# LoRA products on 192 columns, five tanh copies, and moved pieces in the front, the first step and the last one, of an attention-and-FFN layer kernel

## The chip, the cores and the metric

One NeuronCore of a Trainium2 chip runs the kernel. The metric is the device time of one execution in microseconds; lower is better. TensorE (PE) multiplies matrices and writes to PSUM, VectorE (DVE) and ScalarE (ACT) read PSUM and SBUF, GpSimd (POOL) works on SBUF alone, and SyncE (SP) issues the DMAs. Each engine works through its own instructions in program order; semaphores order the engines among each other.

## The reference

One layer over x of shape (4, 1024, 256), all in float32:

```
xn = layernorm(x)
attn:  dxa = shifted(xn) - xn;  xm = xn + dxa * miu_x
       lora_h = tanh(xm @ A_lora)              # 256 -> 5 mixes x 32
       miu_f  = lambda_f + lora_h[f] @ B_lora[f];  in_f = xn + dxa * miu_f      # f = W, K, V, R, G
       k, v, r = in_K @ Wk.T, in_V @ Wv.T, in_R @ Wr.T;  g = silu(in_G @ Wg.T)
       w = td_miu + tanh(in_W @ td_A) @ td_B;  decay = exp(-exp(w))
       y  = RWKV-6 scan over the 1024 tokens, state S of 64 x 64 for each of 4 heads, bonus u
       attn = (groupnorm(y) * g) @ Wo.T
ffn:   fp4_linear(silu(fp4_linear(xn, w_gate)) * fp4_linear(xn, w_up), w_down)  # 256 -> 704 -> 256
       # fp4_linear rounds both operands to a 4-bit grid, in blocks of 16 with a scale each
out  = x + attn + ffn
```

## The kernel before

The 1024 tokens of the 4 rows are worked through in 8 steps (chunks) of 128 tokens, all 4 rows of the batch at once. In each step the scan is done as a tree of 7 levels over the chunk (`level`), plus a state that is carried to the next step. The program is written out by hand, engine by engine: for each step a `front` and then the `levels`, and after the last step a `finish`. What stands in what order on an engine is what the code says; nothing is scheduled.

The work of a step is spread over two: `front(step)` holds the layernorm's products, LoRA, mixes and projections of `step`, and between them what is left of the step before (`prev`): its recurrence, y's groupnorm, output projection, and half of its FFN. `levels(step)` holds the tree of `step` and the first half of its FFN. Step 0's front has no `prev` (`tail=False`); there the FFN weights are rounded, transposed and copied instead. The fronts of steps 1 to 7 are called fronts 1 to 7 here.

The FFN works on 4 batch rows (`b` = 0 to 3) of 128 tokens, each in two halves of the hidden width, so 8 units (`u` = 0 to 7). One unit is 12 products on TensorE (L350, gate and up), a silu on ScalarE (L738), a multiplication on VectorE (`ffn_product`, L1039). Then for each row: `ffn_scale` (L1046 maxima, L1048 reciprocal, L941 normalise), an abs on ScalarE (L746), `ffn_round` (L945 and L947), `scale_hidden` on GpSimd (L1344), `hidden_transposes` on TensorE into PSUM's `ft` (L376), `hidden` on ScalarE (L764, L765: copies `ft` out), `down` on TensorE into `dn`, a part of `ft` (L383), and `add_down` on VectorE (L1073). Row b's transposes wait until `add_down` of row b-1 has read `dn`, as they share `ft` with it.

What else the steps below name, in the order in which it runs in a front:
- `y_bonus` (L1141, VectorE) takes y out of PSUM and is the first VectorE operation of a front; `shift_mix` (L1011) makes xm. The k-v products (L492, TensorE) update the state, which `add_state` (L1173) adds up.
- LoRA: L501, four 128x512 products of xm with `walora`, whose 256 columns are two tiles, [W K V R] and [G G R V]. The two tanh (L808 over both tiles, L809 a copy of W and K to the other lanes) write `lh`, with three tiles of 4 x 32 lanes. The mixes (L330) multiply 32 lanes of `lh` with `wblora`; `LORA_AT` and `MIX_AT` say which lanes hold which mix, as a mix's two column halves are taken from different lanes.
- `stream` (L1024, VectorE) turns each mix into dxa * miu, and GpSimd's `add_x` (L1331 and L1333 for W's two halves, L1338 for the others) adds xn. `wtda` products (L525), K's projection (L341), `wtdb` products (L538) and others follow on TensorE.
- `y_stats` (L1149 and seven small operations, L966 to L975, on `gns`) makes the groupnorm's moments; GpSimd then does a power (L1354) and two passes over yy (L1355, L1360), and TensorE transposes yy (L441). `affine` (ScalarE, L776), `gated` (VectorE, L1156) and the output projection (L449) come later.
- `head_stats(step+1)` does the next chunk's layernorm moments on VectorE (L990, then the same L966 to L975 on `lns`), `head_rstd` their power and product on GpSimd (L1312, L1314), `head_norm` and `head_round` the rounding of xn for the FFN (L932 to L947 on `xv`). `decay_tree` (L1080) makes the tree's decays.

In step 0, the w_gate and w_up transposes run in the front and the w_down ones (`weight_transposes(GU_GROUPS)` and `(GU_GROUPS + 1)`, L433 at the end of `levels`) between the last level and the recurrence; `weight_copy` (L725 to L728) takes each group out of `ft`.

SyncE first loads x of step 0, then the constants by 20 DMAs, then the FFN weights.

## Time and profile before

| | |
|---|---|
| time, median of 3 runs | 741.96 us (741.83 to 742.58) |
| time of the profiled execution | 742.02 us |
| its span | 740.2 us |
| busy: TensorE, VectorE, ScalarE, GpSimd | 640.9 (87%), 571.4 (77%), 309.1 (42%), 265.3 (36%) us |
| mean granted TensorE clock | 0.954 |

The span runs from the first to the last instruction; what lies around it is 1.8 us. A busy share is an average over the whole span, so it doesn't tell which engine is waited for in a given stretch; the timeline does, as it shows after each row how long the engine was idle before it and what it waited for. The granted clock is a share of 2.4 GHz: 1.00 is that, 0.50 is 1.2 GHz.

### The profile page before, as it was taken

The numbers are of one execution on the slowest core, as the hardware profiler recorded it, in microseconds if no ns is written. First come the engines' busy times: TensorE is split into PE (matmuls) and PEld (weight loads), VectorE is DVE, ScalarE is ACT, GpSimd is POOL, SyncE is SP. The second block draws the span as 40 slices with busy tenths as digits, with TensorE's granted clock in tenths as the row PEclk, the third lists the DMA queues.
The fourth block names the chain that finished last, engine by engine and source line by source line (L and its number), as shares of the span: only waits on it lengthen the run. The fifth ranks groups of instructions, "written<-read, shape, count | busy, mean of one in ns | idle before, by whom it ended". The sixth has DMA issues, their size and how long they took to land. (4 is left out here: it accounts for less than half of the span.)

```text
span 740.2 us, 16483 instructions
## 1 busy us (share of the span) xinstructions
PE 640.9 (87%) x7002; PEld 472.6 (64%) x7002; DVE 571.4 (77%) x919; ACT 309.1 (42%) x554; POOL 265.3 (36%) x160
## 2 busy tenths in 40 slices
PE   0468568999989998999989998999899998999776
PEld 0124557577856686568846686568757785568664
DVE  1479875987889789887889788887888775977733
ACT  1214263352726344442727254443626263522412
POOL 2154123730363315531264216431273124441320
PEclk9969898999999999999999999999999998999989
DMA  6300000000000000010000100000000000000000
GB/s 194 128 0 1 2 2 1 1 28 19 16 0 1 30 31 1 1 29 31 2 0 1 31 31 1 1 28 32 2 0 1 2 31 1 1 0 32 1 1 28
DMA packets 14088, 13.80 MB, mean 19 GB/s; under 512 B 2048, under 2 KB 13760, under 8 KB 14016
## 3 DMA queue, kind: packets, MB, share of 16 engines
q1 hardware_dynamic: 14016, 12.76, 5.2%
q8 instruction: 55, 0.90, 0.5%
q14 instruction: 17, 0.14, 0.1%
HBM read 8.56 MB, written 4.19 MB: 17 GB/s over the span
## 5 line engine op out<-in xcount | busy, mean ns | idle before, releaser
L1338 POOL TENSOR_TENSOR xx<-xx,xnt 128x1024 f32<-128x1024 f32 x32 | 80.0, 2499 | 87.0 <-DVE xx L1024 87.0
L383 PE MATMUL ft<-wdn,raw 128*128 128x256 f32 (+1 forms) x384 | 99.2, 401 | 3.6 <-ACT raw L765 3.6
L1344 POOL TENSOR_TENSOR raw<-hv,hsc 128x704 f32<-128x704 f32 x32 | 44.4, 1387 | 151.1 <-DVE hv L947 151.1
L350 PE MATMUL gu<-wgu_hi,xqt_hi 128*128 128x352 f32 x256 | 92.9, 363 | 5.7 <-DVE hv L1039 5.7
L341 PE MATMUL pair<-xx,wproj 128*128 128x512 f32 x192 | 88.7, 612 | 2.9 <-POOL xx L1338 2.9
L383 PEld LDWEIGHTS ft<-wdn,raw 128*128 128x128 f32 (+1 forms) x384 | 70.7, 195 | 28.1 <-issue 15.9
L350 PE MATMUL gu<-wgu_hi,xqt_lo 128*128 128x352 f32 x256 | 83.6, 327 | 0.0
L350 PE MATMUL gu<-wgu_lo,xqt_hi 128*128 128x352 f32 x256 | 83.5, 326 | 0.0
L1096 DVE TENSOR_TENSOR rk_all<-rk_all,dt 128x1024 f32<-128x1024 f32 x48 | 58.8, 1226 | 23.4 <-PE pair L419 23.1
L738 ACT ACTIVATE sg<-gu 128x352 f32<-128x352 f32 x64 | 29.7, 464 | 98.9 <-PE gu L350 97.4
L341 PEld LDWEIGHTS pair<-xx,wproj 128*128 128x128 f32 x192 | 36.6, 196 | 50.3 <-issue 50.3
L1039 DVE TENSOR_TENSOR hv<-gu,sg 128x352 f32<-128x352 f32 x64 | 33.3, 520 | 41.5 <-ACT sg L738 31.8
L419 PE MATMUL pair<-rk_all 64*64 64x32 f32 x3072 | 55.3, 222 | 10.8 <-DVE rk_all L1096 10.2
L1024 DVE SCALAR_TENSOR_TENSOR xx<-pair,vec,dxt 128x512 f32<-128x512 f32 x80 | 55.4, 742 | 10.8 <-PE pair L330 10.8
L419 PEld LDWEIGHTS pair<-rk_all 64*64 64x64 f32 x3072 | 50.1, 136 | 21.0 <-DVE rk_all L1096 11.4
L350 PEld LDWEIGHTS gu<-wgu_hi,xqt_hi 128*128 128x128 f32 x256 | 48.9, 191 | 15.3 <-issue 7.3
L764 ACT COPY raw<-ft 128x640 f32<-128x640 f32 x32 | 22.2, 693 | 85.6 <-PE ft L376 85.6
L376 PE MATMUL ft<-consts,raw 128*128 128x128 f32 x192 | 32.7, 315 | 28.3 <-DVE xl L1073 20.1
L350 PEld LDWEIGHTS gu<-wgu_lo,xqt_hi 128*128 128x128 f32 x256 | 49.1, 192 | 1.7 <-issue 1.7
L350 PEld LDWEIGHTS gu<-wgu_hi,xqt_lo 128*128 128x128 f32 x256 | 48.9, 191 | 0.0
L1407 POOL TENSOR_TENSOR raw<-vv,bon 128x1024 f32<-128x1024 f32 x8 | 15.2, 1903 | 92.3 <-DVE rk_all L1096 92.3
L945 DVE SCALAR_TENSOR_TENSOR hv<-hmg,hv 128x704 f32<-128x704 bf16 x32 | 33.9, 1058 | 16.8 <-ACT hmg L746 16.8
(147 smaller groups left out, 1288.3 us busy)
## 6 DMA issues: line engine op xcount, KB each, us to landing
xl<-in_x SPq DMA_DIRECT2D x8, 512.0 KB, 3.7
out<-raw SPq DMA_DIRECT2D x8, 512.0 KB, 2.8
raw<-in_w_gu SPq DMA_DIRECT2D x1, 1408.0 KB, 9.9
wproj<-in_w_proj SPq DMA_DIRECT2D x1, 1280.0 KB, 6.8
raw<-in_w_dn SPq DMA_DIRECT2D x1, 704.0 KB, 10.0
wblora<-in_b_lora SPq DMA_DIRECT2D x10, 32.0 KB, 1.7
walora<-in_w_lora SPq DMA_DIRECT2D x1, 160.0 KB, 3.0
wtdb<-in_td_b SPq DMA_DIRECT2D x2, 64.0 KB, 2.2
```

The costliest lines, as they stand in the source:

```text
L341: mm = pe.matmul(to[:, h * N:(h + 1) * N], wproj[:, w, k, h * P:(h + 1) * P], xx[:, f, k, :], start=(k == 0), stop=(k == HALVES - 1))
L350: mm = pe.matmul(gu[:, part * 512:part * 512 + HI], xs[:, k, b * L:(b + 1) * L], ws[:, k, c0:c0 + HI], start=(n == 0), stop=(n == len(term ...
L376: tr = pe.transpose(ft[0:w, t * P:(t + 1) * P], hx[:, b % 2, t * P:t * P + w], ident_sb)
L383: mm = pe.matmul(dn, hxt[0:w, t, :], wdn[0:w, t, :], start=(t == 0), stop=(t == KT - 1))
L419: mm = pe.matmul(to[half, c0:c0 + HS // 2].rearrange("p (n m) -> p n m", m=m), kk[rows, hb, half], odd, start=True, stop=True)
L738: act.activation(sg[:, u % 2, :], gu[:, 0:HI], ACT.Silu).then_inc(s_sg, 1)
L945: v.scalar_tensor_tensor(blocks, binade, FLAT, blocks, ALU.max, ALU.add).then_inc(dve_own, dve_did.one())
L1024: ins = v.scalar_tensor_tensor(xx[:, f, h, :], src[:, h * N:(h + 1) * N], lam, dxt[:, h, :], ALU.add, ALU.mult)
L1039: v.tensor_tensor(hidden_blocks(u), blocked(gu[:, 512:512 + HI]), blocked(sg[:, u % 2, :]), ALU.mult).then_inc(s_hm, 1)
L1096: v.tensor_tensor(odd_even, odd_even, bcast(over, m), ALU.mult).then_inc(s_up, 1)
L1338: pool.tensor_tensor(x3, x3, xnt0, ALU.add).then_inc(s_xx, 1)
L1344: pool.tensor_tensor(blocked(hx[:, b % 2, :]), row_blocks(b), bcast(hsc[:, b % 2, 0, :], BLOCK), ALU.mult).then_inc(s_hx, 1)
```

## The change

The core of the diff (left out: names only, `weight_binades` standing in for the tile `wmg`, which is dropped and whose values lie in `sg` now, and `ffn_row`, which is spelled out):

```diff
-LORA_AT = [[W_MIX, K_MIX, V_MIX, R_MIX], [G_MIX, G_MIX, R_MIX, V_MIX]]
-MIX_AT = {W_MIX: [(0, 0), (2, 2)], K_MIX: [(0, 1), (2, 3)], V_MIX: [(0, 2), (1, 3)], R_MIX: [(0, 3), (1, 2)], G_MIX: [(1, 0), (1, 1)]}
+LORA_AT = [[W_MIX, K_MIX, V_MIX, R_MIX], [G_MIX, G_MIX], [V_MIX, R_MIX, W_MIX, K_MIX]]
+MIX_AT = {W_MIX: [(0, 0), (2, 2)], K_MIX: [(0, 1), (2, 3)], V_MIX: [(0, 2), (2, 0)], R_MIX: [(0, 3), (2, 1)], G_MIX: [(1, 0), (1, 1)]}
...
-            for g in range(1, 4):
-                f = LORA_AT[1][g]
-                sp.dma_start(walora[:, :, P + R_LORA * g:P + R_LORA * (g + 1)],
-                             w_lora.rearrange("(h p) c -> p h c", p=P)[:, :, R_LORA * f:R_LORA * (f + 1)]).then_inc(s_const, 16)
-            for t in range(2):
-                for g in range(4):
-                    sp.dma_start(wblora[R_LORA * g:R_LORA * (g + 1), t, :], b_lora[LORA_AT[t][g]]).then_inc(s_const, 16)
-            for f, g in ((W_MIX, 2), (K_MIX, 3)):
-                sp.dma_start(wblora[R_LORA * g:R_LORA * (g + 1), 2, :], b_lora[f]).then_inc(s_const, 16)
+            sp.dma_start(walora[:, :, P + R_LORA:P + HS],
+                         w_lora.rearrange("(h p) c -> p h c", p=P)[:, :, R_LORA * G_MIX:R_LORA * (G_MIX + 1)]).then_inc(s_const, 16)
+            for t, mixes in enumerate(LORA_AT):
+                for g, f in enumerate(mixes):
...
@@ TensorE, front @@
                     mm.then_inc(s_kv, 1)
-                    hidden_transposes(prev, 1)
 
                 if tail:
                     pe.wait_ge(s_y, through(prev))
                 pe.wait_ge(s_xm, through(step))
-                for t in range(2):
-                    for k in range(HALVES):
-                        mm = pe.matmul(pair[0][:, t * N:(t + 1) * N], walora[:, k, t * P:(t + 1) * P], xmt[:, k, :],
+                for k in range(HALVES):
+                    pe.matmul(pair[0][:, 0:N], walora[:, k, 0:P], xmt[:, k, :], start=(k == 0), stop=(k == HALVES - 1))
+                for k in range(HALVES):
+                    for th in range(2):
+                        mm = pe.matmul(pair[0][th * HS:(th + 1) * HS, N:N + N // 2], walora[:, k, P:P + HS], xmt[:, k, th * N // 2:(th + 1) * N // 2],
                                        start=(k == 0), stop=(k == HALVES - 1))
                 mm.then_inc(s_lora, 1)
                 if tail:
                     gate_up(prev, 5)
+                    hidden_transposes(prev, 1)
                 pe.wait_ge(s_lh, through(step))
                 if tail:
...
@@ TensorE, finish @@
                 hidden_transposes(step, 0)
                 gate_up(step, 4)
                 down(step, 0)
+                gate_up(step, 5)
                 hidden_transposes(step, 1)
-                down(step, 1)
-                gate_up(step, 5)
                 gate_up(step, 6)
                 gate_up(step, 7)
+                down(step, 1)
+                y_transposes(step)
                 hidden_transposes(step, 2)
-                y_transposes(step)
                 down(step, 2)
                 hidden_transposes(step, 3)
                 output_projection(step)
...
@@ TensorE, levels @@
                     down(step - 1, 3)
+                else:
+                    weight_transposes(GU_GROUPS)
                 level(step, 3)
                 gate_up(step, 1)
                 level(step, 4)
+                if not tail:
+                    weight_transposes(GU_GROUPS + 1)
                 gate_up(step, 2)
                 level(step, 5)
                 gate(step, 3)
                 level(step, 6)
                 up(3)
                 if not tail:
-                    weight_transposes(GU_GROUPS)
-                    weight_transposes(GU_GROUPS + 1)
                     pe.wait_ge(s_wev, len(weight_groups))
 
             pe.wait_ge(s_const, 16 * CONST_LOADS)
...
@@ ScalarE, front @@
                     silu(prev, 4)
-                    hidden(prev, 1)
                 if not tail:
                     weight_abs(0)
                     weight_abs(1)
                 act.wait_ge(s_lora, through(step))
                 if later(step):
                     act.wait_ge(s_miu, before(step, 5))
-                act.activation(lh[:, 0:2], both(pair[0][:]), ACT.Tanh).then_inc(act_own, act_did.one())
-                act.activation(lh[HS:P, 2], pair[0][0:HS, 0:N], ACT.Tanh).then_inc(s_lh, 1)
+                act.activation(lh[:, 0], pair[0][:, 0:N], ACT.Tanh).then_inc(act_own, act_did.one())
+                act.activation(lh[HS:P, 2], pair[0][0:HS, 0:N], ACT.Tanh).then_inc(act_own, act_did.one())
+                act.activation(lh[0:HS, 2], pair[0][HS:P, 0:N], ACT.Tanh).then_inc(act_own, act_did.one())
+                act.activation(lh[0:HS, 1, 0:N // 2], pair[0][0:HS, N:N + N // 2], ACT.Tanh).then_inc(act_own, act_did.one())
+                act.activation(lh[0:HS, 1, N // 2:N], pair[0][HS:P, N:N + N // 2], ACT.Tanh).then_inc(s_lh, 1)
                 if tail:
                     silu(prev, 5)
+                    hidden(prev, 1)
                 act.wait_ge(s_tda, through(step))
                 if later(step):
                     act.wait_ge(s_wmm, before(step))
...
@@ ScalarE, finish and levels @@
                 hidden(step, 0)
                 silu(step, 4)
+                silu(step, 5)
                 hidden(step, 1)
-                silu(step, 5)
+                silu(step, 6)
                 hidden_abs(step, 2)
-                silu(step, 6)
                 silu(step, 7)
                 hidden_abs(step, 3)
+                affine(step)
                 hidden(step, 2)
-                affine(step)
                 hidden(step, 3)
 
             def levels(step, more=True, tail=True):
                 silu(step, 0)
+                if not tail:
+                    weight_copy(GU_GROUPS)
                 silu(step, 1)
                 keep_block(step, 4)
+                if not tail:
+                    weight_copy(GU_GROUPS + 1)
                 silu(step, 2)
...
-                if not tail:
-                    weight_copy(GU_GROUPS)
-                    weight_copy(GU_GROUPS + 1)
...
@@ VectorE, front @@
                 shift_mix(step)
-                y_stats(prev)
                 ffn_product(prev, 4)
                 add_down(prev, 0)
+                y_stats(prev)
                 add_state(prev)
...
@@ VectorE, finish @@
                 y_bonus(step)
+                ffn_product(step, 4)
                 y_stats(step)
-                ffn_product(step, 4)
                 add_down(step, 0)
                 ffn_product(step, 5)
+                ffn_scale(step, 2)
+                ffn_product(step, 6)
+                ffn_round(step, 2)
+                ffn_product(step, 7)
                 add_down(step, 1)
-                ffn_scale(step, 2)
-                ffn_round(step, 2)
-                ffn_row(step, 3)
+                ffn_scale(step, 3)
                 gated(step)
+                ffn_round(step, 3)
                 add_down(step, 2)
                 add_attention(step)
                 add_down(step, 3)
...
@@ GpSimd, front @@
                 add_x(step, K_MIX, 1)
+                scale_hidden(prev, 2)
                 add_x(step, V_MIX, 2)
-                scale_hidden(prev, 2)
                 add_x(step, R_MIX, 3)
```

What it does to the order, at three places. A row is an instruction with its line, what it writes and reads, the size of its output and, where equal ones follow each other, their count.

TensorE in front 1, from row 0's down products over the k-v products to the `wtda` products; the products between LoRA and the mixes are FFN unit 5 (four sets of three). First the kernel before:

```order
L383 MATMUL ft<-wdn,raw 128x256 x6
L492 MATMUL pair<-vv,ktok 64x64 x16
L376 MATMUL ft<-consts,raw 128x128 x5
L376 MATMUL ft<-consts,raw 64x128
L501 MATMUL pair<-xmt,walora 128x512 x4
L350 MATMUL gu<-wgu_hi,xqt_hi 128x352
L350 MATMUL gu<-wgu_lo,xqt_hi 128x352
L350 MATMUL gu<-wgu_hi,xqt_lo 128x352
...
L330 MATMUL pair<-lh,wblora 128x512 x4
L383 MATMUL ft<-wdn,raw 128x256 x6
L525 MATMUL pair<-xx,wtda 64x256 x4
```

And the changed kernel:

```order
L381 MATMUL ft<-wdn,raw 128x256 x6
L490 MATMUL pair<-vv,ktok 64x64 x16
L497 MATMUL pair<-xmt,walora 128x512 x2
L500 MATMUL pair<-xmt,walora 64x256 x4
L348 MATMUL gu<-wgu_hi,xqt_hi 128x352
L348 MATMUL gu<-wgu_lo,xqt_hi 128x352
L348 MATMUL gu<-wgu_hi,xqt_lo 128x352
...
L374 MATMUL ft<-consts,raw 128x128 x5
L374 MATMUL ft<-consts,raw 64x128
L328 MATMUL pair<-lh,wblora 128x512 x4
L381 MATMUL ft<-wdn,raw 128x256 x6
L525 MATMUL pair<-xx,wtda 64x256 x4
```

LoRA's products (two of 128 columns and four of 64 columns on half the tokens each) follow the k-v products at once, and row 1's six transposes into `ft` stand behind unit 5.

VectorE in front 1, from `shift_mix` on; `gns` is y's groupnorm, `hv` the FFN's product and `xl` the sum that `add_down` writes. Before:

```order
L1011 SCALAR_TENSOR_TENSOR xmt<-dxt,vec,xnt 128x512 x2
L1149 BN_STATS gnst<-yy 128x6 x16
L966 TENSOR_TENSOR gns<-gnst 128x16
...
L975 TENSOR_SCALAR gns<-gns 128x16
L1039 TENSOR_TENSOR hv<-gu,sg 128x22x16
L1073 TENSOR_TENSOR xl<-ft,xl 128x256
L1173 TENSOR_TENSOR state<-pair,state 64x8x64 x2
L990 BN_STATS lnst<-xl 128x6 x4
```

And changed:

```order
L1017 SCALAR_TENSOR_TENSOR xmt<-dxt,vec,xnt 128x512 x2
L1045 TENSOR_TENSOR hv<-gu,sg 128x22x16
L1073 TENSOR_TENSOR xl<-ft,xl 128x256
L1149 BN_STATS gnst<-yy 128x6 x16
L972 TENSOR_TENSOR gns<-gnst 128x16
...
L981 TENSOR_SCALAR gns<-gns 128x16
L1173 TENSOR_TENSOR state<-pair,state 64x8x64 x2
L996 BN_STATS lnst<-xl 128x6 x4
```

Unit 4's product and `add_down(0)` stand ahead of y's moments now.

TensorE in the levels of step 0, without the FFN's products; L419 and L417 are a level's products, L433 and L431 the transposes of w_down into `ft`, L461 and L459 the first of the recurrence. Before:

```order
L419 MATMUL pair<-rk_all 64x32 x64
...
L419 MATMUL pair<-rk_all 64x32 x32
...
L419 MATMUL pair<-rk_all 64x32 x32
...
L402 MATMUL pair<-rk_all 128x64
L409 MATMUL pair<-rk_all 64x64 x15
...
L433 MATMUL ft<-consts,raw 128x128 x10
L433 MATMUL ft<-consts,raw 64x128 x2
L461 MATMUL pair<-state,rk_all 64x128 x16
```

And changed:

```order
L417 MATMUL pair<-rk_all 64x32 x32
L431 MATMUL ft<-consts,raw 128x128 x8
L417 MATMUL pair<-rk_all 64x32 x32
...
L417 MATMUL pair<-rk_all 64x32 x32
L431 MATMUL ft<-consts,raw 128x128 x2
L431 MATMUL ft<-consts,raw 64x128 x2
...
L417 MATMUL pair<-rk_all 64x32 x32
...
L400 MATMUL pair<-rk_all 128x64
L407 MATMUL pair<-rk_all 64x64 x15
...
L459 MATMUL pair<-state,rk_all 64x128 x16
```

The two groups of transposes stand behind levels 2 and 4, and the recurrence follows the last FFN product of the levels.

## Rows read from the trace of the kernel before

**Rows 1.** Timeline of TensorE, front 2: start, us, operation, count [idle before, releaser].

```profile
202.17 2.95 PE L383 MATMUL ft<-wdn,raw 128*128 128x256 f32 x12
...
208.56 1.51 PE L376 MATMUL ft<-consts,raw 128*128 128x128 f32 x6 [2.36 <-DVE xl L1073]
209.86 4.56 PE L501 MATMUL pair<-xmt,walora 128*128 128x512 f32 x8
...
220.33 1.08 PE L525 MATMUL pair<-xx,wtda 128*64 128x256 f32 x8
...
229.91 0.87 PE L376 MATMUL ft<-consts,raw 128*128 128x128 f32 x6 [1.16 <-POOL raw L1344]
```

**Rows 2.** Stretches of fronts 1 and 2: length, engines' busy us (instructions), clock, DMA.

```profile
127.90:131.30 3.40, 3.36 (x13) 1.96 (x14) 3.30 (x7) 0.85 (x2) 3.40 (x2) 1.00 0.00 0
208.40:211.80 3.40, 3.24 (x9) 2.21 (x10) 3.30 (x8) 0.85 (x2) 3.40 (x2) 0.50 0.01 2
```

**Rows 3.** Timeline of VectorE, front 2.

```profile
201.71 1.22 DVE L1141 TENSOR_TENSOR yy<-pair,raw 128x1024 f32<-128x1024 f32 x1
...
204.39 2.11 DVE L1149 BATCH_NORM_STATS2 gnst<-yy 128x6 f32<-128x64 f32 x16
...
212.68 1.80 DVE L970 TENSOR_SCALAR lns<-lns 128x4 f32<-128x4 f32 x1
...
225.64 2.75 DVE L947 SCALAR_TENSOR_TENSOR hv<-hmg,hv 128x704 f32<-128x704 bf16 x1
```

**Rows 4.** Timeline of TensorE, ends of steps 0 and 1, fronts 1 and 7.

```profile
102.42 0.40 PE L402 MATMUL pair<-rk_all 64*128 64x64 f32 x2 [0.23 <-issue]
...
109.10 0.82 PE L433 MATMUL ft<-consts,raw 128*128 128x128 f32 x4 [3.62 <-ACT wdn L725]
...
147.71 0.87 PE L376 MATMUL ft<-consts,raw 128*128 128x128 f32 x6 [1.15 <-POOL raw L1344]
...
191.62 0.40 PE L402 MATMUL pair<-rk_all 64*128 64x64 f32 x2 [0.23 <-ACT near L684]
...
641.49 0.87 PE L376 MATMUL ft<-consts,raw 128*128 128x128 f32 x6 [1.16 <-POOL raw L1344]
```

**Rows 5.** Timeline of VectorE, the starts of fronts 1 and 7.

```profile
121.09 1.22 DVE L1141 TENSOR_TENSOR yy<-pair,raw 128x1024 f32<-128x1024 f32 x1
...
611.87 1.22 DVE L1141 TENSOR_TENSOR yy<-pair,raw 128x1024 f32<-128x1024 f32 x1
```

**Rows 6.** Timeline of ScalarE, front 2: the two tanh.

```profile
214.46 1.03 ACT L808 ACTIVATE lh<-pair 128x1024 f32<-128x1024 f32 x1 [3.51 <-PE pair L501]
215.51 0.59 ACT L809 ACTIVATE lh<-pair 64x512 f32<-64x512 f32 x1
```

**Rows 7.** Timeline of GpSimd, front 2.

```profile
207.70 2.91 POOL L1354 TENSOR_TENSOR gns<-gns,expo 128x16 f32<-128x16 f32 x1 [4.44 <-DVE gns L975]
...
212.55 1.90 POOL L1360 TENSOR_TENSOR yy<-yy,gns 128x1024 f32<-128x1024 f32 x1
215.03 1.01 POOL L1312 TENSOR_TENSOR lns<-lns,expo 128x4 f32<-128x4 f32 x1 [0.57 <-DVE lns L975]
...
218.30 1.18 POOL L1331 TENSOR_TENSOR xx<-xx,xnt 128x512 f32<-128x512 f32 x1 [1.98 <-DVE xx L1024]
...
220.57 2.17 POOL L1338 TENSOR_TENSOR xx<-xx,xnt 128x1024 f32<-128x1024 f32 x1
...
228.47 1.38 POOL L1344 TENSOR_TENSOR raw<-hv,hsc 128x704 f32<-128x704 f32 x1 [0.83 <-DVE hv L947]
```

**Rows 8.** Timeline of SyncE's DMA issues at the start.

```profile
2.71 1.49 SPq L278 DMA_DIRECT2D walora<-in_w_lora  x3
```

**Rows 9.** The tail as one stretch, columns as in rows 2.

```profile
697.44:736.49 39.05, 27.52 (x115) 22.14 (x114) 16.58 (x35) 6.63 (x13) 9.44 (x5) 0.83 0.00 0
```

**Rows 10.** Timeline of TensorE in the tail: row 2's down products.

```profile
724.35 4.45 PE L383 MATMUL ft<-wdn,raw 128*128 128x256 f32 x12 [2.69 <-ACT raw L765]
```

More of the change, by code:

```diff
@@ L125, in build @@
         wproj = sb("wproj", [P, 5, HALVES, C])
-        walora = sb("walora", [P, HALVES, 2 * P])
+        walora = sb("walora", [P, HALVES, P + HS])
         wblora = sb("wblora", [P, 3, C])
@@ L176, in build @@
         hmg = sb("hmg", [P, I], BF16)
-        wmg = sb("wmg", [P, 2, PIECE], BF16)
         hsc = sb("hsc", [P, 2, 2, 2 * NB])
@@ L225, in build @@
         out_v = out.rearrange("b (c t) k -> c t b k", t=L)
-        CONST_LOADS = 20
+        CONST_LOADS = 18
         weight_groups = []
@@ L751, in weight_abs @@
                     act.wait_ge(s_wq, n - 1)
-                act.activation(blocked(wmg[:, n % 2]), weight_values(n), ACT.Abs, scale=HALF_STEP).then_inc(s_wabs, 1)
+                act.activation(weight_binades(n), weight_values(n), ACT.Abs, scale=HALF_STEP).then_inc(s_wabs, 1)
             def head_abs(step):
@@ L960, in weight_round @@
                 v.wait_ge(s_wabs, n + 1)
-                round_to_grid(weight_values(n), blocked(wmg[:, n % 2])).then_inc(s_wq, 1)
+                round_to_grid(weight_values(n), weight_binades(n)).then_inc(s_wq, 1)
             def combine(st, o, count, eps, sign=1):
@@ L1060, in ffn_round @@
                 round_to_grid(row_blocks(b), blocked(hmg[:])).then_inc(s_hqn, 1)
-            def ffn_row(step, b):
-                ffn_product(step, 2 * b)
-                ffn_product(step, 2 * b + 1)
-                ffn_scale(step, b)
-                ffn_round(step, b)
             def add_down(step, b):
```

3 lines of the change are left out of this document (added).

## Prediction

> **What bounds the kernel now.** I read the table of busy shares first (TensorE works most, in every slice but the first and the last few), then the timeline of one middle front engine by engine, then the same stretch in the first and the last front, then the two ends of the program. A step lasts 82 us and TensorE is nearly gapless in it, so a gain can only come from three things: its few idle stretches, the half clock that follows some of them, and the ends of the program, where there is little else to run.
>
> In the middle front [rows 1] TensorE has two idle stretches. Ahead of the transposes L376 at 208.56 it sits 2.36 us, released by VectorE's L1073, which is add_down(0). Ahead of the same transposes at 229.91 it sits 1.16 us, released by GpSimd's L1344, scale_hidden(2). Behind the first one the granted clock is 0.50 for 3.4 us, and the LoRA products L501 run in it; in front 1 the same stretch ran at 1.00 [rows 2]. What the half clock costs can be read without a model: from y_bonus (L1141) to the transposes of row 2 it is 229.91 - 201.71 = 28.20 us here [rows 1, 3] and 147.71 - 121.09 = 26.62 us in front 1 [rows 4, 5]. So 1.58 us, in each of the five fronts 2 to 6.
>
> **Front, first stretch.** With row 1's transposes gone from ahead of LoRA, LoRA needs only shift_mix, which is ready. It can start when the k-v products end, at 208.56 - 2.36 = 206.20 [rows 1]. Two 128-wide products are left, at most half of 4.56 us; the four 64x256 ones have the form of L525, four in 1.08 us [rows 1]. LoRA ends at 206.20 + 2.28 + 1.08 = 209.6 at the latest. Then come five tanh in place of two. The old pair took 1.03 + 0.59 [rows 6]; a half of 512 columns is 0.59, so five are 2.9 us if none is dearer, 3.4 if the 128x512 one costs like 128x1024. The 256-column ones have no row of their own; between nothing and 0.59 I take 0.4. So lh is ready at 212.2 to 213.0 instead of 216.10, the W and K mixes about 1.1 later. TensorE's cover for the tanh, unit 5's products and row 1's transposes, is some 2.8 us, so little idles there.
>
> But the W stream does not start then. VectorE now does ffn_product(4) and add_down(0) ahead of y_stats. Add_down(0) waits for the down product that ends at 202.17 + 2.95 = 205.12 [rows 1], so y_stats starts at about 205.5 instead of 204.39, 1.1 later [rows 3]. Its result starts GpSimd's power and two passes over yy: 207.70 becomes 208.8, and the second pass ends at 212.55 + 1.90 + 1.1 = 215.55 [rows 7]. VectorE can't run past that. Of the next step's layernorm, L970 with four columns a lane took 1.80 us and ended at 214.48, where GpSimd's L1360 ended (214.45) [rows 3, 7]: it was held for the whole pass. So the layernorm's last small ops end at about 216.05, ffn_product(5) and W's stream follow at 216.5; GpSimd, in order, does head_rstd (L1312 started 0.58 after L1360's end, and is done 1.28 later with the small multiply) until 217.4. The add on W's first half (L1331) starts at 217.45 instead of 218.30 [rows 7]. Of some four microseconds that TensorE saves ahead of it, 0.85 arrive: the yy passes are late next, and TensorE idles between down(1) and W's half, 1.7 to 2.7 us.
>
> The Trainium skill ("SBUF — State Buffer", section "SBUF: two separate sides") says of VectorE and GpSimd that a pair of SBUF ports is shared and that this "is an **exclusive lock**, not a bandwidth split". This trace agrees, with the 1.80 us above. By sharing, the layernorm would slip in beside the passes, head_rstd would follow them at 215.6 and the add on W start at about 216.9: 0.5 us more in each of six fronts, 708 by the sum below.
>
> **Front, second stretch.** From the end of the add on K (220.57 + 2.17 = 222.74) to the end of y's transposes (229.91 - 1.16 = 228.75) TensorE and ScalarE take 6.01 us [rows 1, 7]; that stays. The K add now ends at 221.9, so y's transposes end at 227.9. Row 2's input: before, L947 of its rounding was held 2.75 us [rows 3] by the add on V, and scale_hidden(2) came after it, at 228.47 [rows 7]. Now GpSimd waits for the rounding and adds V later, so nothing holds it: normalise ends 0.75 behind the K add (222.65), V's stream 1.40, two roundings 0.9 each, scale_hidden(2) from 225.9 to 227.3. Row 2's transposes start at 227.95 and the 1.16 us are gone. V is not wanted by TensorE for seven microseconds more; the add's new place holds head_norm's last op about 1 us, which decay_tree's own wait covers. From y_bonus the transposes come at 26.24: fronts 2 to 6 gain 1.96, front 1 gains 0.38.
>
> Does the half clock come back behind the new idle stretch? It came after 2.36 us in five fronts, not after a similar one in front 1. Bounds: nothing, or the old 1.58 us. Much of what would run slow there waits for GpSimd's adds anyway, so I take 0.5: fronts 2 to 6 gain **1.45 each, 7.3**; front 1 loses **0.1**. The bounds are 0.4 to 2.0 each.
>
> Front 7 has no next layernorm, so neither lock nor head_rstd. Before, it was 641.49 - 611.87 = 29.62 us to row 2's transposes [rows 4, 5]. The yy passes end 13.85 after y_bonus, both adds on W and that on K take 4.5 more, and the 6.01 us follow: 24.4. I take **5.0** (3.5 to 5.3).
>
> **From step 0 to step 1.** Before, TensorE finished step 0's levels and then had both w_down transposes between it and the recurrence, with 3.62 us of waiting in front of the second [rows 4] and the half clock behind. From the last level's first product (L402) to y_bonus it is 121.09 - 102.42 = 18.67 us there and 201.71 - 191.62 = 10.09 us a step later, where there are no such transposes [rows 3, 4, 5]. All other work between the two is the same. Now the transposes stand behind levels 2 and 4, where TensorE waits for VectorE, and their copies where ScalarE waits for a gate. **8.6** (8.9 to 7.0: if neither place has cover, two groups of 0.82 us [rows 4] cost about 1.6).
>
> **Start.** Two of three small walora loads fall away ahead of everything: 3 issues took 1.49 us [rows 8]; **1.0** (0.5 to 1.0). In front 0 nothing covers the longer tanh chain (+0.9 to 1.3) and LoRA saves 0.7 to 1.2: I take **+0.4** (0 to +1.0). The other moves there (binades in sg instead of wmg, same sizes) cost nothing.
>
> **Tail.** From 697.44 to 736.49 TensorE is busy 27.52 of 39.05 us, so idle 11.5 [rows 9]; six rows in it are longer than the same products at full clock by 5.6 us together (724.35: 4.45 [rows 10] against 2.95 [rows 1]). That leaves 21.9 us of work. In the new order unit 5 runs at once. The idle stretches then are: 0.8 for add_down(0) behind y_stats, 0.65 for ffn_product(6), 3.9 for ScalarE's hidden(2), which stands behind hidden_abs(3) and the affine, 0.6 for scale_hidden(3); 6 us in all. The 3.9 can bring one half-clock stretch, 1.7. 21.9 + 6 + 1.7 = 29.6: **9.5** (11.3 without the clock; 7.0 if the power op, below, is in the way).
>
> **Sum.** 1.0 - 0.4 + 8.6 - 0.1 + 7.3 + 5.0 + 9.5 = 30.9 us. The profiled execution took 742.02 (span 740.2), 0.06 over the median of the runs, so the same base: **711 us**.
>
> **Rivals.** *The fronts give nothing* (the half clock returns each time and lands on K's projection, or the yy passes slip further): fronts 1 to 6 at zero, 718.2. For it: the idle stretch only moves. Against it: the 1.16 us go in any case. *GpSimd's power op holds VectorE in the tail*: L1354 runs 2.91 us [rows 7]; no row here has a held op under it. If it holds, row 2's normalise waits for the pass behind it too, and the tail keeps 2.4 more: 713.4. *The boundary gains nothing*, as another wait takes the place of the two transposes: 719.6; against it, the same work runs in 10.09 us one step later. *W's stream comes with the mixes*, at 214 instead of 216.5 (VectorE and GpSimd both free): another 2.5 us in six fronts, 696; against it stand L970's 1.80 us and GpSimd's order. *Slower*: the half clock stays on in each front. 31 us over seven fronts are 4.4 each, which at half speed are 8.9 us more of it than the 3.4 of [rows 2]. From about 12 us a front it decides; nothing in the trace is near.
>
> **Chances.** The forecast 0.70 (704.5 to 717), no gain in the fronts 0.13, the power op 0.08, the boundary 0.03, early W 0.03, half clock 0.03 (of it a third within 0.2%, about what a measurement of this kernel can tell from no change). Faster 0.97, same 0.01, slower 0.02. The ends of all terms added are 704.6 and 723.6; leaving out 2 in 10, the range is 704 to 719.
>
> **What would show it.** Right: LoRA starts without idle behind the k-v products, at 1.00; a wait of 2 to 3 us on L1331's counterpart ahead of wtda's products; row 2's transposes without idle; 10.1 us from the last level to y_bonus in step 0; a tail 9 to 10 us shorter with its longest wait ahead of down(2). Wrong: a half clock longer than 3.4 us in the fronts, W's stream well ahead of the end of the yy passes, or a new TensorE wait in levels of step 0.

## The result, and the profile after

The changed kernel takes 720.95 us (median of 4 runs, 718.67 to 721.89) against 742.18 for the kernel before in the same series: a ratio of 0.9704, interval 0.9678 to 0.9730. It is faster by 21 us. The forecast was 711.0, its range 704 to 719, so the time lies 2 us outside. The profiled execution has a span of 719.6 us, where the one before had 740.2.

Where the 20.6 us between the two spans come from is read off one instruction, y_bonus on VectorE (L1141), which ends every step. This is VectorE's timeline after, with the first, second, seventh and last of its eight rows; [rows 3, 5] hold the same ones of before, but for the last, which started at 695.16.

```profile
113.15 1.22 DVE L1141 TENSOR_TENSOR yy<-pair,raw 128x1024 f32<-128x1024 f32 x1
...
195.53 1.22 DVE L1141 TENSOR_TENSOR yy<-pair,raw 128x1024 f32<-128x1024 f32 x1
...
605.67 1.22 DVE L1141 TENSOR_TENSOR yy<-pair,raw 128x1024 f32<-128x1024 f32 x1
...
683.35 1.22 DVE L1141 TENSOR_TENSOR yy<-pair,raw 128x1024 f32<-128x1024 f32 x1
```

| stretch | forecast | measured | from the rows |
|---|---|---|---|
| start, step 0 and the boundary, up to the first y_bonus | -9.2 | -7.94 | 113.15 - 121.09 |
| front 1 | +0.1 | +1.76 | 82.38 - 80.62 |
| fronts 2 to 6 | -7.3 | -0.02 | 410.14 - 410.16 |
| front 7 | -5.0 | -5.61 | 77.68 - 83.29 |
| tail, last y_bonus to the end | -9.5 | -8.8 | 36.25 - 45.04 |

The two ends and front 7 came nearly as forecast. Fronts 2 to 6 gave nothing at all, and front 1 lost 1.76 us. The timeline of TensorE in front 2 after the change, from down(1) to row 2's transposes, shows why ([rows 1] are those of before):

```profile
206.91 3.05 PE L381 MATMUL ft<-wdn,raw 128*128 128x256 f32 x12
212.16 0.65 PE L525 MATMUL pair<-xx,wtda 128*64 128x256 f32 x4 [2.20 <-POOL xx L1334]
213.39 1.12 PE L525 MATMUL pair<-xx,wtda 128*64 128x256 f32 x4 [0.58 <-POOL xx L1336]
214.45 2.07 PE L328 MATMUL pair<-lh,wblora 32*128 32x512 f32 x4
216.45 5.30 PE L339 MATMUL pair<-xx,wproj 128*128 128x512 f32 x8
221.68 1.14 PE L538 MATMUL pair<-tdh,wtdb 64*128 64x256 f32 x8
222.85 1.09 PE L439 MATMUL pair<-consts,yy 128*128 128x128 f32 x8
223.78 0.82 PE L374 MATMUL ft<-consts,raw 128*128 128x128 f32 x6
```

The wait of 1.16 us ahead of row 2's transposes, L376 in [rows 1], is gone: L374 has none. Yet they start 223.78 - 195.53 = 28.25 us behind y_bonus, and before it was 28.20. What grew stands in between: V's mix (L328) takes 2.07 us and K's projection (L339) 5.30, with no wait between them. The next view is the same stretch cut into windows (length, then busy us of TensorE, its weight loads, VectorE, ScalarE and GpSimd with counts, granted clock, DMA share, GB/s):

```profile
208.80:212.20 3.40, 1.20 (x7) 0.46 (x5) 3.33 (x7) 0.00 (x0) 3.02 (x5) 1.00 0.00 0
212.60:216.00 3.40, 2.82 (x11) 0.83 (x8) 3.33 (x5) 0.38 (x1) 2.77 (x2) 0.54 0.00 0
216.00:219.40 3.40, 3.40 (x6) 1.40 (x5) 2.92 (x5) 0.79 (x1) 0.00 (x0) 0.50 0.00 0
219.60:223.00 3.40, 3.36 (x14) 1.42 (x13) 3.30 (x5) 1.20 (x2) 3.22 (x2) 0.99 0.00 0
```

From the second of the two idle stretches (2.20 and 0.58 us) on, the clock is at its lower level, 1.2 GHz, for 6.8 us; before, it was there for 3.4 us [rows 2]. Front 1, which ran at 1.00 before, has it too. At the full clock K's projection took 3.67 us, as TensorE's timeline of before shows in front 2:

```profile
222.89 3.67 PE L341 MATMUL pair<-xx,wproj 128*128 128x512 f32 x8 [0.42 <-POOL xx L1338]
```

So it is 1.63 us longer here. It also starts later, as the W products and V's mix ahead of it are slow too: 216.45 - 195.53 = 20.92 us behind y_bonus, where in the first experiment below, at the full clock, it starts at 20.00. That makes 0.92 + 1.63 = 2.55 us of TensorE's path. (V's mix alone is 0.94 us longer than the 1.13 of full clock, but 0.42 of that would be waiting for GpSimd's add on K anyway, as the row above shows.)

GpSimd's timeline shows that the chain which was to set the start of W's stream did so. Its columns are those of [rows 7]:

```profile
202.62 2.91 POOL L1357 TENSOR_TENSOR gns<-gns,expo 128x16 f32<-128x16 f32 x1 [5.54 <-DVE gns L981]
...
207.49 1.90 POOL L1363 TENSOR_TENSOR yy<-yy,gns 128x1024 f32<-128x1024 f32 x1
209.69 1.01 POOL L1315 TENSOR_TENSOR lns<-lns,expo 128x4 f32<-128x4 f32 x1 [0.30 <-DVE lns L981]
...
210.93 1.18 POOL L1334 TENSOR_TENSOR xx<-xx,xnt 128x512 f32<-128x512 f32 x1
```

The add on W's first half starts 210.93 - 195.53 = 15.40 us behind y_bonus; the forecast was 217.45 - 201.71 = 15.74.

At the boundary and in the tail, TensorE's rows after are these: the first product of step 0's last level, then the waits of the tail.

```profile
102.96 0.40 PE L400 MATMUL pair<-rk_all 64*128 64x64 f32 x2 [0.23 <-issue]
...
688.62 0.85 PE L374 MATMUL ft<-consts,raw 128*128 128x128 f32 x6 [0.86 <-DVE xl L1073]
...
692.06 0.43 PE L348 MATMUL gu<-wgu_hi,xqt_hi 128*128 128x352 f32 x1 [0.68 <-DVE hv L1045]
...
702.66 5.53 PE L381 MATMUL ft<-wdn,raw 128*128 128x256 f32 x12 [3.95 <-ACT raw L767]
708.80 0.84 PE L374 MATMUL ft<-consts,raw 128*128 128x128 f32 x6 [0.61 <-DVE xl L1073]
```

From the level to y_bonus it is 113.15 - 102.96 = 10.19 us, as it is a step later (10.09), so the boundary gave 18.67 - 10.19 = 8.48. The tail's four waits are 0.86, 0.68, 3.95 and 0.61 us.

### The profile page after: what moved, and what is told of

It is laid out like the page before. It is cut to its first block, busy times and chain, and to the rows that moved or that the text cites. A ratio compares the mean times of both kernels' runs of the same rounds, so it can differ in the third digit from the quotient of the medians.

```text
span 719.6 us, 16569 instructions
## 1 busy us (share of the span) xinstructions
PE 642.0 (89%) x7034; PEld 465.0 (65%) x7034; DVE 575.5 (80%) x919; ACT 314.7 (44%) x578; POOL 261.2 (36%) x160
## 4 chain that ended last, share of the span: by engine, by line
PE 69%; DVE 16%; POOL 5%; issue 4%; SPq 2%; ACT 2%; DMA 1%; DVEq 0%; ACTq 0%; POOLq 0%
PE gu L348 14%; PE pair L339 12%; PE ft L381 10%; PE pair L417 7%; PE pair L328 4%; PE pair L447 4%; PE pair L559 4%; PE ft L374 3%; DVE gnst L1149 2%; PE pair L459 2%; PE pair L468 2%; DVE rk_all L1096 2%; DVE lns L979 2%; DVE lns L976 1%; POOL xx L1336 1%
## 5 line engine op out<-in xcount | busy, mean ns | idle before, releaser
L1341 POOL TENSOR_TENSOR xx<-xx,xnt 128x1024 f32<-128x1024 f32 x32 | 75.9, 2373 | 71.9 <-DVE xx L1030 71.9
L339 PE MATMUL pair<-xx,wproj 128*128 128x512 f32 x192 | 98.9, 670 | 0.6 <-POOL xx L1341 0.6
L348 PE MATMUL gu<-wgu_hi,xqt_hi 128*128 128x352 f32 x256 | 90.4, 353 | 1.7 <-DVE hv L1045 1.7
L339 PEld LDWEIGHTS pair<-xx,wproj 128*128 128x128 f32 x192 | 40.7, 218 | 58.3 <-issue 58.3
L417 PE MATMUL pair<-rk_all 64*64 64x32 f32 x3072 | 55.3, 222 | 9.3 <-DVE rk_all L1096 9.2
L417 PEld LDWEIGHTS pair<-rk_all 64*64 64x64 f32 x3072 | 50.1, 136 | 19.8 <-DVE rk_all L1096 10.5
L328 PE MATMUL pair<-lh,wblora 32*128 32x512 f32 x160 | 42.9, 727 | 5.3 <-ACT lh L813 2.7
L1357 POOL TENSOR_TENSOR gns<-gns,expo 128x16 f32<-128x16 f32 x8 | 23.3, 2909 | 42.1 <-DVE gns L981 42.1
```

The lines of the kernel that those rows point to most:

```text
L328: return pe.matmul(to[:, h * N:(h + 1) * N], wblora[rows, t, h * P:(h + 1) * P], lh[rows, t, :], start=True, stop=True)
L339: mm = pe.matmul(to[:, h * N:(h + 1) * N], wproj[:, w, k, h * P:(h + 1) * P], xx[:, f, k, :], start=(k == 0), stop=(k == HALVES - 1))
L348: mm = pe.matmul(gu[:, part * 512:part * 512 + HI], xs[:, k, b * L:(b + 1) * L], ws[:, k, c0:c0 + HI], start=(n == 0), stop=(n == len(term ...
L417: mm = pe.matmul(to[half, c0:c0 + HS // 2].rearrange("p (n m) -> p n m", m=m), kk[rows, hb, half], odd, start=True, stop=True)
L1341: pool.tensor_tensor(x3, x3, xnt0, ALU.add).then_inc(s_xx, 1)
```

## Experiments

All of these were timed beside the kernel before, which took 742.2 to 744.1 us in the four series; across series the ratios are to be compared, and their intervals reach 0.2 to 0.4% to either side. "Front" is the time from y_bonus of step 1 to that of step 2, and "tail" from the last y_bonus to the end, both from the profiled execution.

| run | us | ratio (interval) | front | tail |
|---|---|---|---|---|
| before | | 1 | 82.21 | 45.1 |
| changed | 720.95 | 0.9704 (0.9678 to 0.9730) | 82.20 | 36.3 |
| 1 changed + useless products | 707.46 | 0.9535 (0.9494 to 0.9576) | 79.65 | 35.4 |
| 2 changed, unit 6 in the hole | 707.08 | 0.9527 (0.9487 to 0.9567) | 79.60 | 36.5 |
| 3 changed, old LoRA | 721.99 | 0.9724 (0.9681 to 0.9768) | 82.02 | 35.4 |
| 4 changed, y_stats first | 715.23 | 0.9644 (0.9597 to 0.9691) | 81.64 | 35.4 |
| 5 before + useless products | 731.83 | 0.9849 (0.9814 to 0.9885) | 80.63 | 47.9 |
| 6 runs 2 and 4 together | 701.46 | 0.9425 (0.9402 to 0.9448) | 78.72 | 36.7 |
| 7 before, step 0's part alone | 734.43 | 0.9877 (0.9852 to 0.9903) | 82.31 | 45.1 |
| 8 before, tail's part alone | 734.38 | 0.9873 (0.9856 to 0.9890) | 82.06 | 36.2 |
| 9 run 6, tail again | 696.59 | 0.9388 (0.9355 to 0.9421) | 78.73 | 32.0 |
| 10 run 6, hidden(2) ahead of exp | 711.75 | 0.9595 (0.9555 to 0.9635) | 80.21 | 35.4 |
| 11 runs 9 and 10 together | 708.29 | 0.9542 (0.9507 to 0.9576) | 80.20 | 32.0 |
| 12 run 6, POOL's swap undone | 711.07 | 0.9569 (0.9526 to 0.9613) | 79.48 | 35.5 |

### 1: useless products in the idle stretch

```diff
                 if tail:
                     down(prev, 1)
+                    for n in range(3):
+                        pe.matmul(ft[:, 0:N], ident_sb, wproj[:, 0:1, :, :].rearrange("p w h c -> p (w h c)"), start=True, stop=True)
```

> The changed kernel with three products of 128x512 (identity times a weight, into a part of ft that nobody reads then) between down(1) and the wtda products of fronts 1 to 7, about 0.86 us each at full clock: work that does nothing but keep TensorE busy. Theory H, the half clock behind the idle stretch ahead of wtda ate the fronts' gain: no half clock in fronts 1 to 6, row 2's transposes 26.3 us after y_bonus in place of 28.25, 709 us. Rival T, the chain behind GpSimd's adds got longer by itself: transposes stay at 28.2, 721 us or a little more.

It took 707.46 us. TensorE's timeline in front 2 (y_bonus at 192.31) now reads:

```profile
206.68 2.84 PE L519 MATMUL ft<-wproj,consts 128*128 128x512 f32 x6
209.45 1.38 PE L527 MATMUL pair<-xx,wtda 128*64 128x256 f32 x8
210.76 1.13 PE L328 MATMUL pair<-lh,wblora 32*128 32x512 f32 x4
212.31 3.67 PE L339 MATMUL pair<-xx,wproj 128*128 128x512 f32 x8 [0.42 <-POOL xx L1343]
...
218.01 0.82 PE L374 MATMUL ft<-consts,raw 128*128 128x128 f32 x6
```

and two windows over the same products are at the full clock:

```profile
208.80:212.20 3.40, 3.01 (x14) 0.72 (x12) 3.33 (x6) 0.38 (x1) 3.36 (x3) 1.00 0.00 0
212.20:215.60 3.40, 3.29 (x8) 1.44 (x8) 3.37 (x5) 0.79 (x1) 0.00 (x0) 1.00 0.00 0
```

Row 2's transposes come 218.01 - 192.31 = 25.70 us behind y_bonus instead of 28.25. The 2.55 us are all at K's projection, which starts 0.92 us earlier behind y_bonus and takes 3.67 instead of 5.30. GpSimd's add on K ends 19.84 us behind y_bonus in the changed kernel and 19.85 here, so its chain didn't move. Work that computes nothing took 13.5 us off the time. H holds here and T falls. (Each product shows as two in the trace.)

### 2: unit 6 in the same place, and 6: y_stats first as well

```diff
                 if tail:
                     down(prev, 1)
+                    gate_up(prev, 6)
...
                     hidden_transposes(prev, 2)
-                    gate_up(prev, 6)
                     down(prev, 2)
```

> The changed kernel with FFN unit 6's products moved from behind row 2's transposes to behind down(1), so that real work fills the idle stretch. H: no half clock there; row 2's transposes at about 26.3 after y_bonus, then 1.6 us of waiting for ScalarE's copies of row 2 (that unit 6 covered), against 2.2 us saved: 705 us, or 713 if the new 1.6 us bring the half clock back. T: only the saved waiting less the new one, 718 us.

707.08 us: useful work fills the hole as well as useless work. It leaves a wait of 1.56 us ahead of down(2), whose cover it was, and so gains no more than run 1. That wait alone didn't bring the lower clock: the granted clock stays at 1.00 in all seven fronts.

### 3: the old LoRA in the new order

The tiles, the loads, the products and the two tanh of before, everything else as in the changed kernel.

```diff
-LORA_AT = [[W_MIX, K_MIX, V_MIX, R_MIX], [G_MIX, G_MIX], [V_MIX, R_MIX, W_MIX, K_MIX]]
+LORA_AT = [[W_MIX, K_MIX, V_MIX, R_MIX], [G_MIX, G_MIX, R_MIX, V_MIX]]
...
-                for k in range(HALVES):
-                    pe.matmul(pair[0][:, 0:N], walora[:, k, 0:P], xmt[:, k, :], start=(k == 0), stop=(k == HALVES - 1))
...
+                for t in range(2):
+                    for k in range(HALVES):
+                        mm = pe.matmul(pair[0][:, t * N:(t + 1) * N], walora[:, k, t * P:(t + 1) * P], xmt[:, k, :],
...
+                act.activation(lh[:, 0:2], both(pair[0][:]), ACT.Tanh).then_inc(act_own, act_did.one())
+                act.activation(lh[HS:P, 2], pair[0][0:HS, 0:N], ACT.Tanh).then_inc(s_lh, 1)
```

> The changed kernel with the LoRA of before (256 columns, two tanh, 20 constant loads) in the new order. H: in fronts 1 to 7 the mixes have slack, so nothing changes there: 720 to 722 us (front 0 some 1 us shorter by the tanh, 1 us longer by the loads). Rival L, the 192 columns and five tanh are what eats the fronts' gain: 712 us.

721.99 us, the same as the changed kernel within the intervals. The narrower products save 0.64 us in front 2 (1.98 + 1.08 against 3.70 us) and the five tanh take 1.0 longer (2.64 against 1.64); both lie under other work. In this order the LoRA part, which the change's title names first, is worth nothing that can be measured.

### 4: y_stats back in its place

```diff
+                y_stats(prev)
                 ffn_product(prev, 4)
                 add_down(prev, 0)
-                y_stats(prev)
                 add_state(prev)
```

> The changed kernel with y_stats back ahead of ffn_product(4) and add_down(0) in fronts 1 to 7. GpSimd's power and passes start 1.2 us earlier, the add on W's first half at about 14.2 after y_bonus in place of 15.4, TensorE idles some 1.1 us ahead of wtda in place of 2.2. H: the shorter idle stretch brings no half clock, row 2's transposes at about 25, 3.2 us a front: 701 us. T: only the 1.2 us of the earlier start in six fronts: 714 us.

715.23 us, nearer to T's number than to H's, which needs the full clock. It did not come. The first wait fell from 2.20 to 1.37 us, and the clock still went down behind it, in TensorE's timeline and window of front 2:

```profile
210.84 0.65 PE L525 MATMUL pair<-xx,wtda 128*64 128x256 f32 x4 [1.37 <-POOL xx L1334]
212.07 0.74 PE L525 MATMUL pair<-xx,wtda 128*64 128x256 f32 x4 [0.58 <-POOL xx L1336]
212.74 2.07 PE L328 MATMUL pair<-lh,wblora 32*128 32x512 f32 x4
214.75 5.96 PE L339 MATMUL pair<-xx,wproj 128*128 128x512 f32 x8
```

```profile
212.30:219.10 6.80, 6.80 (x13) 2.35 (x10) 6.63 (x8) 1.17 (x2) 2.77 (x2) 0.52 0.00 0
```

W's first half came 0.83 us earlier behind y_bonus (15.80 against 16.63 us at L525), but K's projection, now wholly at the lower clock, took 5.96 against 5.30, so that 0.55 us were left at row 2's transposes (27.70 against 28.25). In front 5 the lower clock lasted 3.4 us instead of 6.8, and that front took 80.02 us where the others of 1 to 6 took 81.4 to 81.7. Front 7, which has no lower clock in either kernel, gained 1.09 us. So the change lost time in the fronts by putting y_stats later. The tail's 0.9 us are not due to it: with 3.4 us of the lower clock in place of 6.8 it took 35.4 us, as it did in runs 1 and 3, where y_stats stays.

Run 6 puts runs 2 and 4 together:

> The changed kernel with both edits that helped alone: unit 6's products behind down(1), and y_stats back ahead of ffn_product(4) and add_down(0). Theory H (the half clock takes the gain, and the y_stats move costs a stretch of its own on GpSimd's path): the two add up, fronts of 78.7 to 79.3 us at clock 1.00, 699 to 703. Rival (with unit 6 in the hole TensorE is the bound there, so that earlier yy passes only give a shorter wait elsewhere): fronts stay at 79.5, 705 to 707.

701.46 us, fronts of 78.72 at the full clock: with the clock out of the way the earlier yy passes arrive in full, 0.88 us a front.

### 5: useless products in the kernel before

```diff
                     mm.then_inc(s_kv, 1)
+                    pe.wait_ge(s_y, through(prev))
+                    for n in range(2):
+                        pe.matmul(pair[0][:, 0:N], ident_sb, wproj[:, 0:1, :, :].rearrange("p w h c -> p (w h c)"), start=True, stop=True)
                     hidden_transposes(prev, 1)
```

> The kernel before with two useless 128x512 products on TensorE in its first idle stretch, between the k-v products and row 1's transposes (into the bank that y_bonus has freed; nothing reads them). Theory H (the half clock behind that idle stretch costs the kernel before the 1.58 us a front that the prediction read from its rows): fronts 2 to 6 go from 82.0 to about 80.5 us each, front 7 and the tail lose a little, the granted clock stays at 1.00 in the fronts, and the time is 733 to 736. Rival R (the front's length is set by VectorE and GpSimd, so that TensorE's clock there costs nothing): 741 to 743, whatever the clock. Second rival S (the two products, 1.9 us, don't fit into the 2.36 us and push LoRA back): clock at 1.00, but 744 to 748.

731.83 us, H, and a little more than it said. TensorE's timeline:

```profile
207.26 1.98 PE L496 MATMUL pair<-wproj,consts 128*128 128x512 f32 x4
209.70 0.85 PE L376 MATMUL ft<-consts,raw 128*128 128x128 f32 x6 [0.45 <-DVE xl L1076]
210.38 3.60 PE L504 MATMUL pair<-xmt,walora 128*128 128x512 f32 x8
```

Beside [rows 1] the transposes fell from 1.51 to 0.85 us and the LoRA products from 4.56 to 3.60: 1.62 us together. The fronts are 80.63 instead of 82.21, and the prediction had read 1.58. Front 7 fell from 83.29 to 80.24 us, while the tail of this execution, the slowest of the four at 735.93 us, grew to 47.9, with 20.4 us of the lower clock in it instead of 13.6. So with both at the full clock the new order is worth 80.63 - 79.65 = 1.0 us a front; with both as they are it is worth nothing, since the lower clock costs 1.58 in the old order and 82.20 - 79.65 = 2.55 in the new one.

### 7 and 8: the two ends, each alone on the kernel before

In run 7 TensorE's levels change as below, and ScalarE's two copies move behind silu(0) and keep_block(4). Run 8 has the three finish functions (TensorE, ScalarE, VectorE) of the changed kernel; their lines are in the change's diff.

```diff
                     down(step - 1, 3)
+                else:
+                    weight_transposes(GU_GROUPS)
...
                 level(step, 4)
+                if not tail:
+                    weight_transposes(GU_GROUPS + 1)
...
-                    weight_transposes(GU_GROUPS)
-                    weight_transposes(GU_GROUPS + 1)
```

> One part alone: the kernel before, with step 0's two groups of w_down transposes and their copies moved among the levels as in the changed kernel, and nothing else. If the parts add: 8.5 us less, 733 to 734.5, with some 10.2 us from step 0's last level to its y_bonus and the fronts as before at 82.0. Rival (the fronts take some of it back, since front 1 then meets the half clock which it escaped before): 735 to 736.

> One part alone: the kernel before, with the last step's orders (TensorE, ScalarE, VectorE) of the changed kernel, and nothing else. If the parts add: 8 to 9 us less, 733 to 734.5, with 36 to 37 us from the last y_bonus to the end and the rest as before. Rival (the tail's gain comes in part from the front ahead of it, which hands row 1 over earlier): 736 to 738.

Run 7 took 734.43 us. Its boundary is 10.2 us as in the changed kernel (last level at 103.41, y_bonus at 113.60). Its front 1 went from 80.62 to 82.33 us, in the way that the rival said: it meets the lower clock, which it had escaped before. The window that answers to the first of [rows 2], in this run:

```profile
120.80:124.20 3.40, 3.40 (x9) 1.80 (x8) 3.30 (x7) 0.85 (x2) 3.40 (x2) 0.53 0.00 0
```

The profiled execution is the slowest of the four (736.6 us), and in microseconds the interval (7 to 11 less) holds both sums, so whether the 1.7 us come off in every execution is open. Run 8 took 734.38 us with a tail of 36.23 in place of 45.1 us: that part adds in full. In one of its fronts, front 5, the lower clock lasted 6.8 us instead of 3.4 behind the same 2.36 us of idle time, and the front took 83.63 instead of 82 us.

### 9, 10 and 11: what still waits

Run 6 has two long waits left: 1.55 us ahead of down(2) in each front, and 3.95 ahead of down(2) in the tail.

Run 9 changes TensorE's and ScalarE's finish:

```diff
-                hidden_transposes(step, 3)
                 output_projection(step)
+                hidden_transposes(step, 3)
...
+                hidden(step, 2)
                 hidden_abs(step, 3)
                 affine(step)
-                hidden(step, 2)
```

Run 10 changes ScalarE's front, where the lines left out are the exp into ee:

```diff
+                if tail:
+                    hidden(prev, 2)
                 act.wait_ge(s_wmm, through(step))
...
-                if tail:
-                    hidden(prev, 2)
```

> The kernel of the sixth run (unit 6 behind down(1), y_stats first) with its longest wait in the tail taken away: ScalarE's hidden(2) ahead of hidden_abs(3), and TensorE's output projection ahead of row 3's transposes. In the sixth run TensorE sits 3.95 us ahead of down(2) for hidden(2), which itself waits only for its turn on ScalarE, and the half clock comes with it. Theory H: down(2) starts some 3 us earlier and the projection fills the wait for row 3, so the tail goes from 36.7 to 32 to 33 us, 697 to 698. Rival (the affine, now behind hidden(2), and the gated product move back and the projection waits for them): the tail loses less than 1 us, 701.

> The kernel of the sixth run with hidden(2) of each front ahead of the decay's exp on ScalarE, so that down(2) needn't wait for the exp: TensorE's last long wait in the front, 1.55 us there. Theory H (TensorE bounds the front, so a shorter wait is a shorter front): 0.66 us less in each of seven fronts, 696 to 697.5. Rival (the decay, 0.5 us later, holds VectorE and through it the next step's start): fronts stay at 78.7, 701 to 702.

> Both edits of the two runs before this one at once, on the kernel of the sixth run. If both help and add: 692 to 694. If only the tail's does: 697 to 698.

Run 9 took 696.59 us with a tail of 31.96 and no lower clock in it, the fastest version here: 6.1% below the kernel before. Run 10 lost 10 us and run 11 with it, neither as expected. ScalarE's timeline in run 6 and then in run 10 (y_bonus at 192.21 and 193.39):

```profile
215.09 1.01 ACT L828 COPY rk_all<-pair 128x1024 f32<-128x1024 f32 x1 [2.28 <-PE pair L339]
216.12 1.28 ACT L835 ACT_TABLE_LOAD   x1
217.42 1.26 ACT L835 ACTIVATE ee<-pair,vec 128x512 f32<-128x512 f32 x2
218.57 0.69 ACT L766 COPY raw<-ft 128x640 f32<-128x640 f32 x1
```

```profile
216.27 1.01 ACT L828 COPY rk_all<-pair 128x1024 f32<-128x1024 f32 x1 [2.28 <-PE pair L339]
219.12 0.69 ACT L766 COPY raw<-ft 128x640 f32<-128x640 f32 x1 [1.84 <-PE ft L374]
...
219.99 1.28 ACT L837 ACT_TABLE_LOAD   x1
221.28 1.27 ACT L837 ACTIVATE ee<-pair,vec 128x512 f32<-128x512 f32 x2
```

A load of the exp's table stands right ahead of the exp. In run 6 it runs before row 2's transposes are done (217.91), while hidden(2) couldn't run yet. In run 10 hidden(2) stands ahead of it and waits 1.84 us for its transposes, and the load and the exp wait behind. The exp starts 27.89 us behind y_bonus instead of 25.21: 2.68 later, the 1.84 and the 0.85 of the two copies, and not the 0.5 of my estimate. That is the rival with a larger price: VectorE's decay_tree waits 2.77 instead of 0.68 us for ScalarE. The granted clock stays at 1.00 in run 10's fronts. TensorE waits 0.94 instead of 1.55 us ahead of down(2), and has new waits of 0.62, 0.21 and 0.88 us behind it. The Trainium skill ("ScalarE: Activation LUTs", section "What ACT_TABLE_LOAD costs") gives 1283 ns for the load and a drain of 1380 ns with it, 2.66 us for every switch to a different set. The load agrees; no drain of that length shows here, since the exp starts 0.01 us behind the load's end.

### 12: GpSimd's swap undone

```diff
-                scale_hidden(prev, 2)
                 add_x(step, V_MIX, 2)
+                scale_hidden(prev, 2)
```

> The kernel of the sixth run with one part of the change undone: GpSimd's scale_hidden(2) again behind the add on V. The prediction's term (1.16 us of TensorE's wait ahead of row 2's transposes go because of the swap): 1.1 us more in each of seven fronts, 708 to 710. Rival (by the rows of the sixth run V's half is ready before the rounding of row 2 ends, so that the add on V delays scale_hidden by 0.4 us and TensorE's work ahead of the transposes covers that): 701 to 702.5.

711.07 us: the prediction's term came back, with more on top of it, and the rival, which I had thought likelier from run 6's rows, was wrong. The rows, VectorE's rounding of row 2 and GpSimd's add on V, then TensorE's transposes:

```profile
215.95 0.87 DVE L951 SCALAR_TENSOR_TENSOR hv<-hmg,hv 128x704 f32<-128x704 bf16 x1
216.86 2.75 DVE L953 SCALAR_TENSOR_TENSOR hv<-hmg,hv 128x704 f32<-128x704 bf16 x1
```

```profile
216.10 2.75 POOL L1341 TENSOR_TENSOR xx<-xx,xnt 128x1024 f32<-128x1024 f32 x1 [2.15 <-DVE xx L1030]
219.69 1.38 POOL L1347 TENSOR_TENSOR raw<-hv,hsc 128x704 f32<-128x704 f32 x1 [0.83 <-DVE hv L953]
```

```profile
221.13 0.88 PE L374 MATMUL ft<-consts,raw 128*128 128x128 f32 x6 [1.16 <-POOL raw L1347]
```

The add on V doesn't only delay scale_hidden by standing ahead of it. It holds the second rounding pass, which scale_hidden waits for: 2.75 us instead of 0.89 without GpSimd beside it (run 6), ended 0.76 behind the add's end. So the wait of 1.16 us is back to the hundredth. Four of the six fronts 1 to 6 then took 81.15 us, with 3.4 us of the lower clock in each, the two others 79.48. So the wait itself costs 79.48 - 78.72 = 0.76 us a front, and the lower clock another 1.67 where it comes. The Trainium skill ("SBUF — State Buffer", section "SBUF: two separate sides") calls the two engines' shared ports an exclusive lock, and these rows agree: where the add and the pass overlap, one of them stands still.

## Why the prediction was wrong

The step that failed is the one that began "Does the half clock come back behind the new idle stretch?" and took 0.5 us a front, between nothing and 1.58. It came back, stayed for 6.8 instead of 3.4 us, and cost 2.55 us in each of fronts 1 to 6 (run 1, by row 2's transposes). Two things were wrong in it.

- *The reason for 0.5*: "much of what would run slow there waits for GpSimd's adds anyway". That holds for the W products and for 0.42 us ahead of K's projection. K's projection itself and all behind it up to the transposes run without a wait, and it was slow for more than half of its length. Its row at the full clock (3.67 us, the row of before above) was there to price it: up to twice the time.
- *The upper bound*: 1.58 was what the lower clock had cost for 3.4 us on other products. The trace of before has a longer stretch, which the prediction didn't read. In front 7, behind the same idle time, the clock was low for 6.8 us (TensorE's timeline, then windows as above):

```profile
618.72 1.51 PE L376 MATMUL ft<-consts,raw 128*128 128x128 f32 x6 [2.36 <-DVE xl L1073]
620.02 5.98 PE L501 MATMUL pair<-xmt,walora 128*128 128x512 f32 x8
```

```profile
617.80:621.20 3.40, 2.48 (x8) 1.96 (x9) 2.06 (x4) 0.85 (x2) 3.34 (x2) 0.53 0.00 0
621.20:624.60 3.40, 3.40 (x5) 1.33 (x5) 0.00 (x0) 0.00 (x0) 3.32 (x2) 0.50 0.00 0
```

In front 1, at 1.00, the same two groups took 0.85 and 3.60 us. So the rows of before held a cost of 3.04 us, nearly twice the bound taken.

With 2.55 in place of 0.5, fronts 2 to 6 gain 1.95 - 2.55 = -0.6 each by the prediction's own sum, and front 1 loses 2.2; measured were 0.0 and 1.8. The fronts 1 to 6 are 9 of the 10 us by which the sum missed. The rival "the fronts give nothing" named the place, K's projection, and had 0.13; its 718.2 is 2.7 us short. (The ends of all terms add up to about 705 and 724, not to 704.6 and 723.6; either pair holds the measured time, which the range of 704 to 719 left out.)

The other steps, by the rows:

- **Front, everything but the clock: right.** LoRA without idle time behind the k-v products; W's add at 15.40 us (15.74); 2.2 us of idle time behind down(1) (1.7 to 2.7); the layernorm held to the end of the yy passes; the 1.16 us gone, and shown by run 12 to be due to the swap. At the full clock the transposes come at 25.70 us, 0.5 sooner than the 26.24 forecast.
- **Boundary: right**, 8.48 (8.6), and run 7 shows it alone.
- **Start and front 0: missed by 1.1 us.** The start gained 1.5 us (first LoRA product 27.44 to 25.98), more than the 1.0. But 192 columns saved nothing there: the LoRA products took 3.78 + 1.98 us, nearly twice the 1.98 + 1.08 of a later front, against 5.40 before. The granted clock reads 1.00 in that stretch, so why they are slow is open. The tanh chain was longer by 1.0, and so W's mixes start only 0.16 us earlier. The last level even starts 0.54 later, behind slower products in between (K's projection in step 0 6.07 us against 5.46, the first gate products 3.88 against 3.52). That part is not clear of the spread: in runs 5 and 8, whose step 0 is that of before, the last level starts at 103.35 and 103.14 where before it was 102.42.
- **Front 7: right**, 5.61 (5.0), a little past the 5.3 allowed; row 2's transposes come 24.11 us behind y_bonus, against the 24.4 worked out.
- **Tail: right in its waits**, 0.86, 0.68, 3.95 and 0.61 against the 0.8, 0.65, 3.9 and 0.6 worked out. The clock behind the 3.95 was low for 6.8 us and cost 5.53 - 2.95 = 2.6 instead of 1.7, and the tail gained 8.8 instead of 9.5. In runs 1, 3 and 4, with the same orders in the tail, it was low for 3.4 us and the tail took 35.4 us, a gain of 9.6. Row 2's normalise took 0.89 us beside the power op, so that rival fell.
